# A four-layer gated stack on one core: row transfers sent in pairs that are waited for

### Which function is being tuned?

```python
    x = x + jnp.tanh(g_xattn[3]) * _L3_xattn_ref(_layernorm(x, axis=-1), ctx_1024, ...)
    x = x + jnp.tanh(g_ffn[3]) * _L3_ffn_ref(_layernorm(x, axis=-1), L3_ffn_Wg, L3_ffn_W_in, L3_ffn_W_out)

        def _moe_forward(x, Wg, W_in, W_out):
            ...
            C = int(math.ceil(K * S / E * CAP_FACTOR))
            probs = jax.nn.softmax(xf @ Wg, axis=-1)
            top_vals, top_idx = jax.lax.top_k(probs, K)
            flat_idx = top_idx.T.reshape(-1)
            onehot = jax.nn.one_hot(flat_idx, E, dtype=jnp.int32)
            cum = jnp.cumsum(onehot, axis=0) - 1
            ...
            keep = loc < C
            ...
            buf = jnp.zeros((E, C + 1, h), x.dtype).at[e_flat, l_flat].set(xk)
            ...
            out_e = jnp.einsum('ecf,efh->ech', hid, W_out)
            ...
            y = (gathered * gates[..., None]).sum(axis=1)
```

### What does the change do?

For blocks 0 to 4 of the eight, GpSimd waits after the first two of four transfers of a send until those two have landed. Before the first-choice send of such a block it also waits until the second-choice rows of the same block have landed. Blocks 5 to 7 are left as they were.

```diff
                 elif i:
                     pool.wait_ge(dma_second[(i - 1) % 2], SECONDS[i - 1])
+                if first and i < NB3 - 3:
+                    pool.wait_ge(dma_second[i % 2], SECONDS[i])
                 k, done = (0, dma_slots) if first else (1, dma_second[i % 2])
                 start, n = ROUTED3[i]
+                before = 16 * start if first else SECONDS[i] - 16 * n
                 for t in range(start, start + n):
+                    if i < NB3 - 3 and t > start and (t - start) % 2 == 0:
+                        pool.wait_ge(done, before + 16 * (t - start))
                     nc.gpsimd.indirect_dma_start(
                         rows3, bass.IndirectOffsetOnAxis(slots3[:, k, t:t + 1].bitcast(u32), 0), xw[:, t, :], None,
                         bounds_check=NE3 * CAP3 - 1, oob_is_err=False).then_inc(done, 16)
```

### What does the profiler show before the change?

One profiled execution on the slowest core, in us unless ns is written; L12 is line 12 of the kernel. 1 busy time (PEld: TensorE's weight loads), 2 busy tenths in 40 slices (PEclk: granted clock), 3 DMA queues, 4 the chain that ended last, 5 costly groups with the idle time before them and its releaser, 6 DMA issues.

```text
span 1134.7 us, 17793 instructions
## 1 busy us (share of the span) xinstructions
PE 1007.5 (89%) x6226; PEld 610.3 (54%) x6226; DVE 745.9 (66%) x2233; ACT 502.4 (44%) x1004; POOL 426.2 (38%) x659
## 2 busy tenths in 40 slices
PE   8999999998899989998899999999999783698880
PEld 6356666665344454357766666655444441365660
DVE  2757999997876677746776555555777666434337
ACT  2656566763344446531233333323444331345536
POOL 0062444444544252033334221004245636165553
PEclk7999999998999979987999999999998985799995
DMA  8079000000000030000034444330000101510028
GB/s 197 1 259 305 16 1 1 1 2 19 1 1 2 2 119 1 0 1 1 1 80 102 95 92 86 76 76 1 1 20 27 32 20 45 202 34 31 31 67 285
DMA packets 43976, 66.20 MB, mean 58 GB/s; under 512 B 6289, under 2 KB 26488, under 8 KB 43122
## 3 DMA queue, kind: packets, MB, share of 16 engines
q1 hardware_dynamic: 39282, 56.59, 18.2%
q0 software_dynamic: 4608, 8.50, 2.3%
HBM read 42.57 MB, written 23.55 MB: 58 GB/s over the span
## 4 chain that ended last, share of the span: by engine, by line
PE 56%; issue 23%; DVE 10%; ACT 4%; DMA 2%; another core or an unknown queue 2%; POOL 1%; SPq 0%; DVEq 0%; POOLq 0%; ACTq 0%
PE bank L1208 8%; PE bank L496 5%; PE bank L539 5%; PE bank L1224 5%; PE bank L1270 3%; PE bank L642 3%; PE bank L440 3%; PE bank L525 2%; PE bank L532 2%; PE bank L1281 2%; ACT att L1489 1%; PE bank L712 1%; PE bank L661 1%; PE bank L971 1%
## 5 line engine op out<-in xcount | busy, mean ns | idle before, releaser
L1208 PE MATMUL bank<-big_b 128*128 128x512 f32 x288 | 137.3, 601 | 0.0
L2300 DVE TENSOR_REDUCE nmax<-bank 128x16 f32<-128x1024 f32 x64 | 78.0, 1219 | 57.1 <-PE bank L648 29.8
L1694 ACT ACTIVATE att<-bank 128x512 f32<-128x512 f32 (+1 forms) x72 | 42.9, 596 | 136.3 <-PE bank L1208 135.9
L1826 POOL TENSOR_SCALAR xn<-xw,mean,rstd 128x128 f32<-128x128 f32 x62 | 49.5, 807 | 127.5 <-DVEq L2861 90.3
L2049 POOL DMA_INDIRECT expert_outs<-big_a,big_b x70 | 68.1, 972 | 63.0 <-DVE big_a L2937 42.6
L1224 PEld LDWEIGHTS bank<-big_b,att 128*128 128x128 f32 (+1 forms) x576 | 73.3, 192 | 32.6 <-issue 18.9
L2039 POOL DMA_INDIRECT expert_rows<-xw,big_b x64 | 63.3, 989 | 67.3 <-DVEq L2402 50.6
L2797 DVE TENSOR_TENSOR att<-att,bank 128x512 f32<-128x512 f32 (+1 forms) x72 | 49.2, 684 | 58.5 <-PE bank L1224 55.6
L1224 PE MATMUL bank<-big_b,att 128*128 128x128 f32 (+1 forms) x576 | 78.1, 278 | 3.7 <-DVE xw L2157 2.4
L1489 ACT ACTIVATE att<-bank 128x1024 f32<-128x1024 f32 x64 | 62.0, 1021 | 43.8 <-PE bank L688 43.8
L1270 PE MATMUL bank<-big_b 128*128 128x384 f32 (+2 forms) x192 | 73.6, 524 | 1.4 <-DVE big_b L2931 0.7
(11 more groups left out here) (450 smaller groups left out, 2203.8 us busy)
## 6 DMA issues: line engine op xcount, KB each, us to landing
big_a<-gates SPq DMA_DIRECT2D x14, 1024.0 KB
expert_rows<-big_b SPq DMA_DIRECT2D x1, 5240.0 KB
expert_outs<-big_b SPq DMA_DIRECT2D x1, 4096.0 KB
big_a<-expert_outs SPq DMA_DIRECT2D x16, 256.0 KB
big_a<-expert_rows SPq DMA_DIRECT2D x1, 2620.0 KB
last_expert_outs<-big_b SPq DMA_DIRECT2D x1, 2048.0 KB
big_a<-in_mask SPq DMA_DIRECT2D x2, 1024.0 KB, 14.0
big_b<-in_w_in SPq DMA_DIRECT2D x1, 2048.0 KB, 8.1
```

The costliest lines, as they stand in the source:

```text
L1208: mm = nc.tensor.matmul(bank[2 * (n % 3) + k][:, :], w13[:, k, c * 128:(c + 1) * 128], xnT_all[:, g * GW:(g + 1) * GW], start=True, stop=True)
L1826: ins = nc.gpsimd.tensor_scalar(xn[:, b % 2, j], x[:, t], mean[:, t:t + 1], rstd[:, t:t + 1], SUB, MUL)
L2300: nc.vector.tensor_reduce(nmax[:, j], psum[:, 2048:3072].rearrange("p (h t) -> p h t", t=T), AX.X, MAX, negate=True).then_inc(s.free, 1)
```

### What were the times without the change?

| What | Value |
|---|---|
| Time, median of 3 runs (lowest to highest) | 1134.82 us (1134.65 to 1136.17) |
| Profiled execution: time, span | 1136.52 us, 1134.7 us |
| TensorE matmul, busy | 1007.5 us (89%) |
| VectorE, busy | 745.9 us (66%) |
| GpSimd, busy | 426.2 us (38%) |
| Granted TensorE clock, mean | 0.934 |
| GpSimd issues of row transfers (L2039) | 64, 63.3 us, 972 ns each |
| Idle time of GpSimd before these, until slots are known (L2402) | 50.6 us in 7 waits |
| of it before blocks 2, 3 and 4 | 7.00, 5.24 and 5.27 us |

### What did the forecast say?

The prediction took TensorE to set the pace; GpSimd's added waits, about 3 us per block, fit its idle time, so the path's sum was zero: 1135.0 us, 8 times in 10 between 1133.6 and 1138.5.

### Faster or slower?

New time over old: 0.9909, so faster.

The change makes the kernel faster: 1125.64 us (median of 13 runs, 1120.48 to 1134.63) against 1135.16 us before (13 runs, 1133.44 to 1144.64). The ratio is 0.9909, with a 95% interval of 0.9882 to 0.9937; the median falls by 9.5 us.

A forecast was written before the change was run, and what follows sets the result against it.

The forecast's parts named there:

- The change removes nothing: Sends of blocks 0 to 4: the change only adds waits, about 1.5 us per send, 3 us per block; sum on path zero.
- TensorE set the pace: Stretch of the sends: TensorE bounds it; GpSimd's time matters only where another engine waits for its tiles or slots.
- The landing: Wait for a pair inside a send: bounded at about 1.5 us, from the last transfer and TensorE going on at 971.30.
- worst case: Mid-stretch landing that GpSimd waits for takes about 4 us, not 1.5; a block gains some 9 us.
- each block ends its lateness before the next: Blocks 0 to 4: GpSimd, 3 us later per block, catches up in idle times of 3.83 to 13.20 us.
- the strongest way to slower: From the second block on, TensorE waits for norms after 4 us landings; about 1145 us, chance of slower 0.16.
- The tail: Blocks 5 to 7: they start when their slots are known, as before; no time added.

### Why was the prediction wrong?

The main cause: while GpSimd issues row transfers without a pause, TensorE's results are signalled late to ScalarE and VectorE, and the change breaks these trains into pairs. With the waits for pairs alone the kernel took 1125.87 us against 1136.30, a ratio of 0.9912, which is the whole gain of the change (0.9909). With both sends of a block put together, so that eight transfers follow each other unpaused in each of blocks 0 to 4, it took 1153.66 us against 1137.88. With a pause of GpSimd arithmetic in place of each wait for a pair it took 1129.24 us, so most of the gain comes without waiting for a landing.

- **"The change removes nothing" is the step that failed.** The prediction counted the waits that the change adds and asked only whether they fit into GpSimd's idle time. What the transfers do to other engines while they are issued was not in the sum. In the traces, ScalarE and VectorE, idle, start more than 0.3 us after the end of the matmul that they wait for 22 times before and 9 times after; between the slots of block 0 and of block 5, which VectorE works out at 832.9 and 936.6 us before, TensorE is idle for 4.35 us less and, at a granted clock of 1.00 instead of 0.93, busy for 5.65 us less.
- **The evidence stood in the trace of before.** ScalarE waited 5.34 us at line 1481 and VectorE 4.19 us at line 2314 for "remote", an unknown releaser, though their matmuls had ended 3.75 and 3.07 us earlier, and both went on 1.4 to 1.5 us after the last of eight transfers was issued. The prediction did not ask what these waits were: it held that TensorE set the pace and took its rate as given.
- **The landing was mis-sized.** The prediction took 1.5 us, from the wait behind the last send; a pair costs GpSimd 2.09 to 2.20 us beyond the end of its issue in seven of ten cases, and up to 3.61 us in the other three. Its worst case, 4 us, was nearer, and the kernel became faster all the same.
- **So the idle time did not hold the lateness.** The prediction said that each block ends its lateness before the next. GpSimd goes into block 1 with 0.15 us of idle time instead of 3.83, and into block 5 straight behind block 4 instead of after 13.20 us. TensorE waits for norms three times, 1.9 us in all. That such waits would be dear was the strongest way to slower; they are outweighed.
- **The tail is not as before.** The prediction let blocks 5 to 7 run as before. In the trace of after, ten transfers run in one train, the last two of the late block 4 and the eight of block 5; ScalarE waits 5.34 us in it, and this part takes 36.3 us instead of 32.3. With the waits for pairs alone, where block 4 was done in time, it took 32.4 us.
- **Not the reasons.** The additional wait for the second-choice rows alone gives a ratio of 0.9971, with an interval that reaches 1. A pause of the same length behind each send, which delays GpSimd and leaves the trains of four whole, gives 0.9994. Rows of 16 instead of 524 bytes leave 18 late starts.

On "Tensor Engine Instruction (MATMUL, LD_WEIGHTS)" the Trainium skill, in Perfetto Trace Analysis, says that the end of a matmul in a profile is an estimate, and that the signal goes out later, when PSUM has acknowledged the writes. The trace agrees that the two can part: the matmul that ends at 921.83 by the profile has its signal recorded at 925.56. Whether the result itself or only its signal was late, no run here can tell.

Some things stay open. Breaking only the train of eight, by the wait for second-choice rows or by a pause behind each send, won 0 to 3 us, less than the stall of 3.75 us and the lower clock behind it suggest. In the trace with that wait alone, block 4 became shorter (21.5 instead of 23.2 us), but the granted clock fell in block 3 instead, which took 21.7 us instead of 20.0; with the pause behind each send it fell in none of blocks 0 to 3, with no fewer late starts than before the change (27 against 22). So part of what a train costs hangs on when the clock falls, and no run here shows what tips it.

Whether it is the unpaused issuing or the number of transfers under way at once that delays the signals is not shown: every run that broke the trains limited both. Every time here is of a recorded execution, with a span and a granted clock of its own; what the trains cost without recording, no run shows.

With one profile for each kernel, it is also not settled whether it is chance that the untouched part before the sends took some 4 to 10 us longer in the traces of the three kernels with broken sends (the change, its waits for pairs alone, the pause in their place: TensorE turns the first tiles of the last attention at 783.8 to 785.4 us, against 775.8 to 779.9 in the five others). The later turns go with a lower granted clock between 500 and 600 us, long before the first send: 0.80 after the change and with the pairs alone, 0.83 with the pause inside, 0.83 to 0.88 in the others. The medians include it, whatever it is.

### What carries over to other kernels?

Small indirect transfers that GpSimd issues without a pause can slow engines that have nothing to do with them; look for starts that come late behind a finished matmul, and for idle time put down to an unknown releaser, and see whether they end when the train does. Where GpSimd has time to spare, break such trains into twos by a wait; a pause of GpSimd arithmetic won less here (1129.24 us instead of 1125.87), and moving its other work in between was not tried. An engine that is off the critical path is not free of charge as long as its transfers run beside the path.

This kernel still has such trains. After the change, GpSimd sends the experts' results (L2054) in unpaused trains too, ten transfers from 1007.93 to 1020.42 us for example, and ScalarE and VectorE wait for an unknown releaser again:

```profile
1006.53 0.59 ACT L1721 COPY big_b<-bank 128x512 f32<-128x512 f32 x1 [2.48 <-remote]
...
1019.32 0.49 ACT L1728 ACTIVATE big_b<-bank 128x384 f32<-128x384 f32 x1 [2.36 <-remote]
```

Whether pairs win there too was not tried.

### What did the runs show of the hardware?

- From the profiled end of a matmul to the start of an idle engine that waits for it pass 0.05 us in the median: 0.4 to 1.1 us in the late starts at pairs of indirect transfers of 128 rows, 0.3 to 1.7 us in those at trains of four, and 3.1 to 4.4 us for ScalarE at the end of the trains of eight of blocks 0 to 4, where the signal comes about 1.4 us after the last issue has ended. The length of a train does not settle it alone: in the eight of block 5 before the change, idle engines start 0.9 us late. TensorE follows ScalarE within 0.05 us in the same stretch.
- The number of bytes doesn't matter for this: 16 bytes per row do as 524.
- Behind a stall at a train of eight the granted clock fell from 2.4 to 1.2 GHz, and the same four matmuls (L642) took 2.08 instead of 1.13 us; with trains of eight in every block this came in all five, and the clock over the stretch was 0.85.
- A pair of indirect transfers lands 2.09 to 2.20 us after its issue has ended in seven of ten cases, and 2.99 to 3.61 us in three, as the waits of GpSimd show. On "Anatomy of one DMA — SWDGE (gpsimd) path" the Trainium skill, in DMA: Bandwidth & Descriptors, gives about 2.0 us of fixed cost, setup included, for a transfer from GpSimd. The shortest waits agree with that only from the end of the issue; from the start of the second issue, which takes 0.97 us, the same landings take 3.06 us.
